# Linear-attention chunks 0 and 1 ahead of the first scores, their weight loads ahead of and between the stack loads

## The chip, the cores and the metric

The kernel runs on the 8 cores of one Trainium2 chip, one sequence of 512 tokens per core. Each core has TensorE (matmuls; PE in the rows), VectorE (DVE), ScalarE (ACT), GpSimd (POOL) and SyncE (SP), which here only issues DMAs. Every engine works through its own instructions in order and waits on semaphores for the others. The metric is the device time of the slowest core, in microseconds.

## The reference, cut to what matters

Two branches are computed from x and added to it: a linear attention over 32 heads of 64 (no softmax), and a transformer block with causal softmax attention over 16 heads of 16, followed by a mixture of 8 experts with the best two per token.

```
xn = layernorm(x)
# linear attention
q, k, v = relu(xn @ Wq), relu(xn @ Wk), xn @ Wv          # 32 heads of 64
kv = einsum('bhsd,bhse->bhde', k, v)
out = einsum('bhsd,bhde->bhse', q, kv) / clip(q . k.sum(2), 1e-6)
lin = out @ Wo + bo
# block with softmax attention and experts
xr = rmsnorm(xn, w_ln1)
h = softmax(causal(q2 @ k2.T / 4)) @ v2                  # 16 heads of 16
y = xn + h @ Wo2.T
moe = sum over the two best experts of Wd(silu(Wg z) * (Wu z)) * share, z = rmsnorm(y, w_ln2)
result = x + lin + y + moe
```

## The kernel before, in words

Every fp32 matrix is held as a high part in fp32r and a low part (what is left), and a product is three matmuls: high by high and the two mixed ones. So each result in PSUM leaves it twice: ScalarE writes the high part and VectorE the low part. Results stand in a ring of five PSUM banks; a matmul step may begin when the step five before it in the ring has been emptied.

**Linear attention** is cut into 8 chunks of 4 heads. A chunk has the steps `k` (2 on TensorE), `v` (2), `q` (2), `kv` (2), `kh` (no TensorE: ScalarE and VectorE split the summed kv), `o` (4), `oT` (2 transposes of o), and for each pair of chunks two `y` steps (the product with Wo). A chunk's weights are four pieces (k, v, q, o) of 256 KB. SyncE loads a piece into `raw_a` (line 358), ScalarE copies its high part to `Wa_hi` and GpSimd subtracts for `Wa_lo` (line 482); the two together are a `W` step. `raw_a` has one place for each piece, so the load of a piece of chunk c waits for the `W` of that piece of chunk c - 1.

**Softmax attention** starts with q and k of all heads (`qf`, `kf`), which wait for `x2T`, the transposed and scaled xn. They are stored to a DRAM scratch (`store_qk`, 8 stores of 256 KB) and read back as `qstack` and `kstack` (`stack_qk`, twice 16 DMAs, line 375), so that one matmul covers the three products of a score. Half b of the stacks (heads of half b) is needed by units 0 to 3 (b = 0) and from unit 4 on (b = 1) in each row of tiles. There are 32 score units (i, hp): i is the tile of queries, from 3 (512 keys) down to 0 (128 keys), hp a pair of heads. A unit is: `S` (4 matmuls to the one buffer `scores`, then the row maximum on VectorE, line 990), `E` (exponential on ScalarE, two instructions), `T` twice (transposes, emptied by ScalarE and VectorE) and `AV`. `S` of a unit waits for `E` of the unit before, since `scores` is one buffer.

After the last unit come `foT`, `yf`, the routing, and the blocks of the experts.

**What sets the order.** One string, `SCHEDULE`, lists the steps in the order in which all compute engines take them; each engine leaves out steps that it has no part in. SyncE's order is written out by hand: x, two pieces `load_f`, the norm weight `w1`, the pieces of chunk 0, then `bias`, `w2` and `raw_r` on one semaphore, and then

```
            store_qk(0)
            store_qk(1)
            stack_qk(0)
            stack_qk(1)
            load_chunk(1, 0, 3)
```

In `x2T`, ScalarE waits for `const_in`, which all four of w1, bias, w2 and raw_r must have reached.

The names in the rows: `Wa_hi<-raw_a` is the high copy of a `W` step; `kq_hi<-ring` that of k or q; `kv_rest` and `kv_sum` belong to `kv`, `kv_hi` and `kv_lo` to `kh`; `sc<-scores` is `E`; `pv<-ring` is `T`; `ring<-ident,sc` is `T` on TensorE; `mixed<-pv` is `AV`; `tokens<-ring` or `ring<-ident,tokens` belong to o and oT (the second also to foT).

Of the kernel before, what the change touches and what calls it, by code (L numbers as in the profile page):

```python
# [28 lines left out]
S, D = 512, 256  # L29
# [43 lines left out]
    k v v k q kv S kv E q kh S T T o E W W o o W o S AV T T k E oT k oT S T T W E v v AV AV W W S T T E kv W kv k  # L73
    S T E AV T q kh q S T T W k W E v v S AV T T o o E kv AV S o E o T T kv AV S T AV E oT k S T T T E oT q q S ew
    y AV AV E S kh W T T E T T v S E y AV AV W S W T T T E T k W AV S T T E W AV o o o S o E v T S T AV T T E kv
    kv S AV T E W T k S oT oT E AV q q T S kh T AV T T W E k o W S o W o o E AV AV S T T v E v T T S AV oT T E T
    oT AV kv kv S T T E q AV S AV T y E S T T y E T AV S T E T kh k W AV S W T T E k q S AV T T AV E v v S T T W E
    o o W o AV S o AV T E T kv T T kv AV W AV W W foT q foT kh q oT oT ws W yf yf o rms o o o xm v v k mT mT oT oT
    ws k logits y rank ew ws y top q ew scatter scatter kv kv q v scatter k scatter kh v scatter k scatter scatter
    scatter o o W ws o kv o kv ws q q kh oT oT W jT o o o o G jT U oT oT G jT ws hT y y U ew ew places ws ws dn hT  # L80
    ws res ws ws G dn jT jT U ew ws put ws G hT U ew ws dn ws put ew hT ws put
# [72 lines left out]
def program(nc, x, wa, wf, we, wr, w_ln1, w_ln2, bo, out, stack_store, x_places):  # L154
    with ExitStack() as ctx:
# [162 lines left out]
        constants, const_in, split_r = sem("constants"), sem("const_in"), sem("split_r")  # L318
        x_in, wf_in = [sem(f"x_in{t}") for t in range(NT)], [sem(f"wf_in{n}") for n in range(4)]
# [7 lines left out]
        CONSTANTS, CONST_IN = 25, 64  # L327
# [19 lines left out]
        def _(sp):  # L347
# [32 lines left out]
            for t in range(NT):  # L380
                sp.dma_start(xin[:, t], rows(x)[:, t]).then_inc(x_in[t], 16)
            load_f(0)
            load_f(1)
            sp.dma_start(w1[:], w_ln1).then_inc(const_in, 16)
            load_chunk(0, 0, 2)
            load_f(2)
            load_f(3)
            load_chunk(0, 2, 4)
            sp.dma_start(bias[:], bo.partition_broadcast(P)).then_inc(const_in, 16)
            sp.dma_start(w2[:], w_ln2.partition_broadcast(P)).then_inc(const_in, 16)  # L390
            sp.dma_start(raw_r[:], wr).then_inc(const_in, 16)
            store_qk(0)
            store_qk(1)
            stack_qk(0)
            stack_qk(1)
            load_chunk(1, 0, 3)
            for c in range(2, CH + 1):
                if c < CH:
                    load_chunk(c, 0, 3)
# [756 lines left out]
```

## Time and profile before

| what | value |
|---|---|
| time, median of 3 runs | 377.75 us (377.39 to 380.44) |
| profiled execution, slowest core (core 3) | span 375.7 us |
| the same execution, spans of all cores | 365.2 to 375.7 us |
| TensorE busy in it | 310.4 us, 83% |
| VectorE / ScalarE / GpSimd busy | 68% / 53% / 34% |
| data moved by DMA | 48.17 MB |

The span runs from a core's first to its last instruction; the time of a run also takes in what lies around it, about 2 us here if the profiled execution was like the median one. Busy time of TensorE is modelled, and overlaps small gaps between matmuls; gaps that the rows give as idle before an instruction are the ones that count.

### The profile page before, as it was taken

To read this page: it belongs to the slowest core of one execution; us is meant where nothing else is said; L and a number is where in the kernel's file an instruction comes from. 1 tells how busy PE (TensorE), PEld (TensorE's weight loads), DVE (VectorE), ACT (ScalarE), POOL (GpSimd) and SP (SyncE) were. 2 spreads that over 40 slices of the span, in tenths; PEclk is the share of its full clock that TensorE was granted. 3 is DMA by queue.
4 is the path that set the end of the run, shared out by engine and by line. 5 is a ranking of instruction groups with operands and counts; after the bars stand their busy time and mean duration, and the time that the engine had idled before them with its cause. 6 is when DMAs were issued, how large, how long until landed. Compare 5 with 4: busy or idle time off the path is not lost.

```text
span 375.7 us, 5808 instructions; the slowest of 8 cores (365.2 to 375.7 us)
## 1 busy us (share of the span) xinstructions
PE 310.4 (83%) x2253; PEld 268.9 (72%) x2253; DVE 255.8 (68%) x517; ACT 197.7 (53%) x385; POOL 127.0 (34%) x116
## 2 busy tenths in 40 slices
PE   1287449599999999999999999959987987787970
PEld 0267327588887888888988999948875876576760
DVE  4236616268788587778568996536679699999950
ACT  3325206477656674766466570335536577667730
POOL 5023100323300141130035400651057577787732
PEclk9869958799999999999999997967999899999997
DMA  7609999626993020120013030633468699899422
GB/s 109 199 20 263 127 127 128 150 84 153 143 115 128 30 82 32 31 84 2 2 56 85 22 148 0 201 114 57 168 224 244 207 281 292 294 278 250 142 30 28
DMA packets 23419, 48.17 MB, mean 128 GB/s; under 512 B 6368, under 2 KB 13536, under 8 KB 21472
## 3 DMA queue, kind: packets, MB, share of 16 engines
q1 hardware_dynamic: 18688, 21.18, 29.0%
q0 software_dynamic: 4704, 26.63, 24.6%
q8 instruction: 18, 0.29, 0.3%
q14 instruction: 9, 0.07, 0.1%
HBM read 40.02 MB, written 7.78 MB: 127 GB/s over the span
## 4 chain that ended last, share of the span: by engine, by line
PE 54%; DMA 16%; DVE 12%; SPq 7%; issue 4%; POOL 3%; ACT 2%; another core or an unknown queue 1%; POOLq 0%; ACTq 0%
PE ring L548 34%; DMA out<-raw_a,number_of 9%; DMA raw_a<-wa 6%; PE scores L646 5%; DVE Wa_lo L891 4%; SPq L375 4%; PE ring L655 4%; PE ring L611 3%; PE scores L649 2%; PE ring L555 2%; PE mixed L669 2%; DMA raw_r<-wr 2%; POOL kstack L522 1%; PE ring L614 1%; ACT Wa_hi L734 1%
## 5 line engine op out<-in xcount | busy, mean ns | idle before, releaser
L482 POOL TENSOR_TENSOR Wa_lo<-raw_a,Wa_hi 128x512 fp32r<-128x512 f32 x32 | 41.0, 1292 | 172.8 <-ACT Wa_hi L734 172.8
L548 PE MATMUL ring<-Wa_hi,xT_hi 128*128 128x256 f32 x128 | 38.7, 302 | 5.0 <-POOL Wa_lo L482 4.3
L734 ACT ACTIVATE pv<-ring 128x512 f16<-128x512 f32 (+4 forms) x66 | 26.6, 443 | 29.4 <-PE ring L655 26.3
L734 ACT ACTIVATE kq_hi<-ring 128x512 fp32r<-128x512 f32 x47 | 28.1, 597 | 25.8 <-PE ring L548 22.3
L548 PE MATMUL ring<-Wa_lo,xT_hi 128*128 128x256 f32 x128 | 37.1, 290 | 0.0
L548 PE MATMUL ring<-Wa_hi,xT_lo 128*128 128x256 f32 x128 | 37.0, 289 | 0.0
L990 DVE TENSOR_REDUCE minus_max<-scores 128x2 f32<-128x1024 f32 (+3 forms) x32 | 26.2, 820 | 13.8 <-PE scores L649 13.6
L531 POOL DMA_INDIRECT out<-raw_a,number_of x15 | 28.5, 1901 | 20.2 <-DMA out<-raw_a,number_of 19.8
L734 ACT ACTIVATE sc<-scores,minus_max 128x512 f32<-128x512 f32 (+3 forms) x64 | 30.3, 530 | 8.7 <-DVE minus_max L990 8.6
L646 PE MATMUL scores<-kstack,qstack 64*128 64x512 f32 (+3 forms) x64 | 27.1, 423 | 8.9 <-DMA kstack<-stack_store 8.5
L994 DVE TENSOR_TENSOR pv<-ring,pv 128x512 f16<-128x512 f32 (+3 forms) x64 | 28.7, 484 | 8.0 <-ACT pv L734 7.8
L548 PEld LDWEIGHTS ring<-Wa_hi,xT_hi 128*128 128x128 f32 x128 | 25.5, 199 | 5.5 <-POOL Wa_lo L482 4.6
L548 PEld LDWEIGHTS ring<-Wa_lo,xT_hi 128*128 128x128 f32 x128 | 25.5, 200 | 0.0
L548 PEld LDWEIGHTS ring<-Wa_hi,xT_lo 128*128 128x128 f32 x128 | 25.4, 198 | 0.0
L611 PE MATMUL ring<-v,kq_hi 128*128 128x260 f32 x64 | 19.9, 372 | 6.1 <-DVE kq_lo L941 6.1
L655 PE MATMUL ring<-ident,sc 128*128 128x128 f32 x160 | 23.5, 276 | 0.0
L734 ACT ACTIVATE Wa_hi<-raw_a 128x512 fp32r<-128x512 f32 x32 | 19.6, 633 | 7.0 <-DMA raw_a<-wa 6.3
L646 PEld LDWEIGHTS scores<-kstack,qstack 64*128 64x128 f32 x64 | 12.0, 187 | 15.6 <-DMA kstack<-stack_store 8.7
L555 PE MATMUL ring<-ident,tokens 128*128 128x128 f32 x88 | 13.9, 297 | 8.7 <-DVE tokens L919 8.1
L548 PE MATMUL ring<-kv_hi,kq_hi 128*128 128x130 f32 x64 | 17.9, 280 | 0.7 <-DVE kv_lo L891 0.7
L611 PEld LDWEIGHTS ring<-v,kq_hi 128*128 128x128 f32 x64 | 13.5, 216 | 6.7 <-DVE kq_lo L941 6.7
L548 PE MATMUL ring<-qstack,x2T_hi 128*128 128x512 f32 x32 | 13.4, 420 | 5.8 <-POOL kstack L522 2.9
(245 smaller groups left out, 986.1 us busy)
## 6 DMA issues: line engine op xcount, KB each, us to landing
raw_a<-wa SPq DMA_DIRECT2D x32, 256.0 KB, 3.3
raw_e<-we POOLq DMA_DIRECT2D x3, 1536.0 KB
pv<-we POOLq DMA_DIRECT2D x3, 1536.0 KB
tokens<-we POOLq DMA_DIRECT2D x2, 1536.0 KB
qstack<-stack_store SPq DMA_DIRECT2D x16, 128.0 KB, 11.9
kstack<-stack_store SPq DMA_DIRECT2D x16, 128.0 KB, 12.6
x_places<-zeros SPq DMA_DIRECT2D x1, 1920.0 KB, 18.9
raw_a<-x_places SPq DMA_DIRECT2D x15, 128.0 KB, 4.3
```

The lines of the kernel that those rows point to most:

```text
L375: sp.dma_start(to[at:at + FD, b * GP:(b + 1) * GP, :].bitcast(F32), heads).then_inc(stacks_in[b], 16)
L482: last = nc.gpsimd.tensor_tensor(chunk_weight(1, c, j).rearrange("p c n -> p (c n)"), raw_a[:, j, :], chunk_weight(0, c, j).rearrange("p c ...
L531: pool.indirect_dma_start(out=out, out_offset=bass.IndirectOffsetOnAxis(ap=number_of[:, j:j + 1], axis=0), in_=yb[:, j % YR], in_offset=No ...
L548: last = nc.tensor.matmul(to, left(a, c), right(b, c), start=n == 0, stop=n == len(pairs) - 1)
L555: last = nc.tensor.transpose(to[:, t * P:(t + 1) * P], src[:, t, c * P:(c + 1) * P], ident[:])
L611: last = nc.tensor.matmul(to[:, 0:4 * VW], left, v_both[:, t, :, heads, :], start=t == 0, stop=t == NT - 1)
L646: nc.tensor.matmul(scores[:, j, 0:(i + 1) * P], qstack[rows, hp, i * P:(i + 1) * P], kstack[rows, hp, 0:(i + 1) * P], start=True, stop=False)
L655: last = nc.tensor.transpose(to[:, kb * P:(kb + 1) * P], sc[:, slot, j, kb * P:(kb + 1) * P], ident[:])
L734: return nc.scalar.activation(to, src, func, **kw)
L891: return nc.vector.tensor_tensor(to, src, hi.bitcast(F32), ALU.subtract)
L990: last = nc.vector.tensor_reduce(minus_max[:, n % 2, :], scores[:, :, 0:(i + 1) * P], AX.X, ALU.max, negate=True)
L994: last = nc.vector.tensor_tensor(pT[1][:, slot, j, 0:(i + 1) * P], src[:, 0:(i + 1) * P], pT[0][:, slot, j, 0:(i + 1) * P], ALU.subtract)
```

## The change

There are three parts. (1) `SCHEDULE` is written anew up to the last eight score steps: chunks 0 and 1 are done whole before the first `S`, and the steps of chunks 2 to 5 stand between the score units in smaller portions. From `W T T W AV AV W foT` on the order is as it was. (2) On SyncE, w1 goes out ahead of the first `load_f`, with a semaphore of its own (`w1_in`), for which `x2T` now waits; raw_r gets one too. (3) The loads of chunk 1 (k, v, q) no longer stand behind the stacks: k stands ahead of the first stores, v between the stores, and q between the two halves of the stacks.

```
-    k v v k q kv S kv E q kh S T T o E W W o o W o S AV T T k E oT k oT S T T W E v v AV AV W W S T T E kv W kv k
...
+    k k v v W W q q kv kv W kh o o o o k k oT v oT v q q kv kv kh W W o o o o W oT oT S E S T T E S AV T W T E k S T W
+    T E k AV AV W S T v T E v S T kv E AV kv T S T k T E q S AV q T T ew E AV y S E kh T T W AV S v T AV y E S T W T T
...
-        CONSTANTS, CONST_IN = 25, 64
+        CONSTANTS, CONST_IN = 25, 32
...
             for t in range(NT):
                 sp.dma_start(xin[:, t], rows(x)[:, t]).then_inc(x_in[t], 16)
+            sp.dma_start(w1[:], w_ln1).then_inc(w1_in, 16)
             load_f(0)
             load_f(1)
-            sp.dma_start(w1[:], w_ln1).then_inc(const_in, 16)
             load_chunk(0, 0, 2)
             load_f(2)
+            load_chunk(0, 2, 3)
             load_f(3)
-            load_chunk(0, 2, 4)
+            load_chunk(0, 3, 4)
+            sp.dma_start(raw_r[:], wr).then_inc(raw_r_in, 16)
             sp.dma_start(bias[:], bo.partition_broadcast(P)).then_inc(const_in, 16)
             sp.dma_start(w2[:], w_ln2.partition_broadcast(P)).then_inc(const_in, 16)
-            sp.dma_start(raw_r[:], wr).then_inc(const_in, 16)
+            load_chunk(1, 0, 1)
             store_qk(0)
+            load_chunk(1, 1, 2)
             store_qk(1)
             stack_qk(0)
+            load_chunk(1, 2, 3)
             stack_qk(1)
-            load_chunk(1, 0, 3)
...
-                    act.wait_ge(const_in, CONST_IN)
+                    act.wait_ge(w1_in, 16)
...
                 if s == ("W", 0, 3):
+                    act.wait_ge(raw_r_in, 16)
```

On ScalarE, from the last weight copy of chunk 0 on. Before:

```order
L734 ACTIVATE Wa_hi<-raw_a 128x512 [waits raw_o_in]
L877 ACTIVATE WrT_hi<-raw_r 128x16
L734 ACTIVATE kq_hi<-ring 128x512 [waits pe_steps]
L734 ACTIVATE v<-ring 128x2x4x64 [waits constants,pe_steps] x2
L734 ACTIVATE kq_hi<-ring 128x512 [waits pe_steps] x2
L734 ACTIVATE kv_rest<-ring 128x130 [waits pe_steps] x2
L734 ACT_TABLE_LOAD
```

And now (`raw_k_in`, `raw_v_in`, `raw_q_in` are the landings of chunk 1's three pieces):

```order
L738 ACTIVATE Wa_hi<-raw_a 128x512 [waits raw_k_in]
L738 ACTIVATE Wa_hi<-raw_a 128x512 [waits raw_v_in]
L738 ACTIVATE kq_hi<-ring 128x512 [waits pe_steps] x2
L738 ACTIVATE kv_rest<-ring 128x130 [waits pe_steps] x2
L738 ACTIVATE Wa_hi<-raw_a 128x512 [waits raw_q_in]
L738 ACTIVATE kv_hi<-kv_sum 128x260 [waits dve_steps]
L738 ACTIVATE kq_hi<-ring 128x512 [waits pe_steps] x2
L738 ACTIVATE oT_hi<-ring 128x512 [waits pe_steps]
```

The three weight copies of chunk 1 stood behind the first exponentials; now the one that waits for the landing of piece q stands directly ahead of `kv_hi`, the high part of chunk 0's kv, without which chunk 0's `o` can't start.

On SyncE, the end of the stack loads. Before:

```order
L375 DMA qstack<-stack_store 16x4x512 [waits fqk_stored1]
L375 DMA kstack<-stack_store 16x4x512
...
L358 DMA raw_a<-wa 128x512 [waits pool_steps] x6
L358 DMA raw_a<-wa 128x512
```

And now, from the last stores to the second half of the stacks (16 stack DMAs stand on either side of the second raw_a row):

```order
L359 DMA raw_a<-wa 128x512 [waits pool_steps]
L366 DMA stack_store<-tokens 128x512 [waits dve_steps]
L366 DMA stack_store<-tokens 128x512 x3
L376 DMA qstack<-stack_store 16x4x512 [waits fqk_stored0]
L376 DMA kstack<-stack_store 16x4x512
...
L359 DMA raw_a<-wa 128x512 [waits pool_steps]
L376 DMA qstack<-stack_store 16x4x512 [waits fqk_stored1]
L376 DMA kstack<-stack_store 16x4x512
```

Piece v of chunk 1 moved ahead of the second group of stores; piece q moved from behind all 32 stack DMAs to behind the first 16.

On TensorE, around the first scores. Before, `S` of the first unit stood between the two kv steps of chunk 0:

```order
L611 MATMUL ring<-v,kq_hi 128x260
L646 MATMUL scores<-kstack,qstack 128x512 [waits constants,stacks_in0]
L649 MATMUL scores<-mask,ident 128x128
L646 MATMUL scores<-kstack,qstack 128x512
L649 MATMUL scores<-mask,ident 128x128
L611 MATMUL ring<-v,kq_hi 128x260
```

And now, behind chunk 1's oT:

```order
L559 MATMUL ring<-ident,tokens 128x128 x7
L650 MATMUL scores<-kstack,qstack 128x512 [waits constants,stacks_in0]
L653 MATMUL scores<-mask,ident 128x128
L650 MATMUL scores<-kstack,qstack 128x512
L653 MATMUL scores<-mask,ident 128x128
L650 MATMUL scores<-kstack,qstack 128x512 [waits act_steps]
L653 MATMUL scores<-mask,ident 128x128
L650 MATMUL scores<-kstack,qstack 128x512
L653 MATMUL scores<-mask,ident 128x128
L659 MATMUL ring<-ident,sc 128x128 x8
```

The first two units' scores now stand next to each other, with no step of a chunk between them.

## Rows read from the trace of the kernel before

**Rows 1.** The page: its first line, and landing of w1 (DMA, KB, us)

```profile
span 375.7 us, 5808 instructions; the slowest of 8 cores (365.2 to 375.7 us)
w<-w_ln SPq DMA_DIRECT2D x1, 1.0 KB, 7.7
```

**Rows 2.** Timeline, first transposed inputs: start, us, engine, line, what, idle before it

```profile
16.84 0.69 ACT L734 ACTIVATE x2T_hi<-ring,w 128x512 fp32r<-128x512 f32 x1 [4.66 <-DMA raw_r<-wr]
19.97 0.80 PE L548 MATMUL ring<-x2T_hi,F_hi 128*128 128x512 f32 x1 [7.67 <-DVE x2T_lo L926]
```

**Rows 3.** Stretches: busy us (x count) of PE, PEld, DVE, ACT, POOL; PEclk, DMA, GB/s

```profile
12.30:19.97 7.67, 0.00 (x1) 0.00 (x1) 2.83 (x5) 2.27 (x4) 1.27 (x1) 0.70 0.42 118
19.97:25.15 5.18, 5.18 (x12) 4.16 (x13) 0.69 (x1) 0.60 (x1) 0.00 (x0) 0.50 0.00 0
52.59:59.32 6.73, 6.35 (x19) 4.26 (x19) 1.67 (x3) 2.88 (x5) 0.00 (x0) 0.50 1.06 128
66.75:71.09 4.34, 0.01 (x2) 0.01 (x1) 0.00 (x0) 1.27 (x3) 1.33 (x2) 0.87 0.65 173
71.09:76.40 5.31, 5.31 (x25) 5.31 (x26) 2.06 (x4) 3.82 (x7) 2.42 (x2) 0.50 0.57 137
77.57:202.38 124.81, 124.40 (x1125) 107.62 (x1125) 93.13 (x210) 78.08 (x185) 24.84 (x20) 1.00 0.36 71
```

**Rows 4.** DMAs by tile: last stack DMAs of each half, then chunk 1's three pieces

```profile
L375 SPq DMA_DIRECT2D kstack<-stack_store x1: 423/423/423, 40.2 to 40.2; - x1
DMA to landing us min/median/max: 12.4/12.4/12.4
...
L375 SPq DMA_DIRECT2D kstack<-stack_store x1: 423/423/423, 47.6 to 47.6; - x1
DMA to landing us min/median/max: 20.9/20.9/20.9
...
L358 SPq DMA_DIRECT2D raw_a<-wa x3: 428/428/429, 48.1 to 49.0; - x3
DMA to landing us min/median/max: 20.9/21.1/22.0
```

**Rows 5.** Timeline: where chunk 0 starts and where TensorE or ScalarE waited

```profile
33.37 0.28 PE L548 MATMUL ring<-Wa_hi,xT_hi 128*128 128x256 f32 x1
42.92 0.36 PE L611 MATMUL ring<-v,kq_hi 128*128 128x260 f32 x1 [1.51 <-DVE kq_lo L941]
52.59 0.79 PE L646 MATMUL scores<-kstack,qstack 64*128 64x512 f32 x1 [8.49 <-DMA kstack<-stack_store]
69.06 1.30 ACT L734 ACTIVATE Wa_hi<-raw_a 128x512 fp32r<-128x512 f32 x2 [5.60 <-DMA raw_a<-wa]
71.09 0.58 PE L548 MATMUL ring<-Wa_hi,xT_hi 128*128 128x256 f32 x1 [4.33 <-POOL Wa_lo L482]
```

**Rows 6.** Chain that ended last: TensorE's work by step (start, us, engine, line, count)

```profile
77.20 0.44 PE ring L555 x4
79.69 2.86 PE ring L548 x24
91.24 2.77 PE ring L548 x12
102.86 1.29 PE ring L548 x12
```

**Rows 7.** Timeline: a score unit's first matmul and its exponentials, for i = 3, 2, 1

```profile
56.71 1.28 ACT L734 ACT_TABLE_LOAD   x1
88.68 0.50 PE L646 MATMUL scores<-kstack,qstack 64*128 64x512 f32 x1
91.27 1.27 ACT L734 ACTIVATE sc<-scores,minus_max 128x512 f32<-128x512 f32 x2 [0.27 <-DVE minus_max L990]
105.48 0.44 PE L646 MATMUL scores<-kstack,qstack 64*128 64x384 f32 x1
107.64 1.05 ACT L734 ACTIVATE sc<-scores,minus_max 128x384 f32<-128x384 f32 x2 [2.20 <-DVE minus_max L990]
140.81 0.38 PE L646 MATMUL scores<-kstack,qstack 64*128 64x256 f32 x1
142.59 0.84 ACT L734 ACTIVATE sc<-scores,minus_max 128x256 f32<-128x256 f32 x2 [2.02 <-DVE minus_max L990]
```

**Rows 8.** Timeline, VectorE and ScalarE on the way from kv to o

```profile
59.63 0.43 ACT L734 ACTIVATE kv_hi<-kv_sum 128x260 fp32r<-128x260 f32 x1
60.39 0.42 DVE L891 TENSOR_TENSOR kv_lo<-kv_sum,kv_hi 128x260 fp32r<-128x260 f32 x1
```

More of the change, by code:

```diff
@@ L72 @@
 SCHEDULE = """
-    k v v k q kv S kv E q kh S T T o E W W o o W o S AV T T k E oT k oT S T T W E v v AV AV W W S T T E kv W kv k
[L74 to L81, printed above, removed]
+    k k v v W W q q kv kv W kh o o o o k k oT v oT v q q kv kv kh W W o o o o W oT oT S E S T T E S AV T W T E k S T W
+    T E k AV AV W S T v T E v S T kv E AV kv T S T k T E q S AV q T T ew E AV y S E kh T T W AV S v T AV y E S T W T T
+    W E S k AV AV W E S W T T o E T o T S o E AV o AV S T v T T kv E T kv AV S W T T k E AV oT S E oT T S q T AV q T T
+    E kh S AV W T E k T S o E AV W T S o T AV W T T o E S o E AV AV v S T v T E oT T T oT S AV kv T E kv T AV q S T y
+    T E y AV S AV kh T E k S T W T E W T AV k S T q E T v AV S v T T W E S AV o T T o AV E W S T o T E o AV S kv AV T
+    kv E T W T T W AV AV W foT q foT kh q oT oT ws W yf yf o rms o o o xm v v k mT mT oT oT ws k logits y rank ew ws y
+    top q ew scatter scatter kv kv q v scatter k scatter kh v scatter k scatter scatter scatter o o W ws o kv o kv ws
+    q q kh oT oT W jT o o o o G jT U oT oT G jT ws hT y y U ew ew places ws ws dn hT ws res ws ws G dn jT jT U ew ws
+    put ws G hT U ew ws dn ws put ew hT ws put
 """
@@ L318, in program @@
         constants, const_in, split_r = sem("constants"), sem("const_in"), sem("split_r")
+        w1_in, raw_r_in = sem("w1_in"), sem("raw_r_in")
         x_in, wf_in = [sem(f"x_in{t}") for t in range(NT)], [sem(f"wf_in{n}") for n in range(4)]
```

## The prediction

> **What bounds the kernel now.** I began with the stretches. From 77.57 to 202.38 us, where the score units run, TensorE is busy 124.40 of 124.81 us at clock 1.00 [rows 3]: that stage is bound by TensorE. So what can be gained lies ahead of it, and there the timeline's idle times are read one by one. There are three long ones. TensorE sits 7.67 us until 19.97, because ScalarE held `x2T` for 4.66 us until raw_r, the last of four small loads, had landed [rows 2]. It waits 8.49 us for the first half of the stacks until 52.59, and 4.33 us until 71.09 for chunk 1's weights, for whose landing ScalarE waits 5.60 us [rows 5]. After each of the three the granted clock is 0.50 (1.2 GHz) for a while: 5.2, 6.7 and 5.3 us [rows 3]. Work done in such a stretch takes twice as long, so they cost about 2.6, 3.4 and 2.6 us.
>
> The second thing to see is the transfer queue. The last stack DMA of half 0 goes out at 40.2 and lands 12.4 us later, at 52.6; that of half 1 goes out at 47.6 and lands at 68.5; the three weight pieces issued from 48.1 on land 20.9 to 22.0 us later, at 69.0 to 71.0, right behind it [rows 4]. So 16 stack DMAs take 16 us (68.5 - 52.6), about 1.0 us each, and what SyncE issues behind them lands behind them.
>
> **The change part by part.** Times are of the profiled core, whose span is 375.7 us [rows 1] against a median of 377.75: I add 2.05 for what lies around it. The order from foT on is the same, and every load there waits for work that moves with it, so I count the shift of foT, at 202.38 before, and take that of the end to be the same.
>
> (a) *x2T waits for w1 alone.* w1 was issued at 3.6 and landed within 7.7 us [rows 1], by 11.3; it now goes out earlier. x2T then starts at 16.84 - 4.66 = 12.2, and TensorE 3.13 us later as before (19.97 - 16.84), at 15.3: 4.7 us sooner. The clock had fallen in that idle time (0.70 from 12.30 to 19.97 [rows 3]) and TensorE's history until 15 us is unchanged, so I take 5.2 to 6.7 us at 1.2 GHz again, up to 0.8 us more lost than before; bounds 3.9 to 6 us of gain (the upper end if the clock stays up). I take 4.3. Chunk 0 starts at 33.4 - 4.3 = 29.1, and the stores and stacks move with it.
>
> (b) *Loads.* Piece k of chunk 1 goes out in a quiet time. Piece v stands ahead of the second stores and costs the queue about 0.7 us: the three pieces landed 20.9 us to 22.0 us after issues 0.5 us apart, which gives that spacing. Half 0 of the stacks is in at 52.6 - 4.3 + 0.7 = 49.0. Piece q, behind it, lands at 49.7. Half 1 is in at 52.6 - 4.3 + 1.4 + 16 = 65.7, and chunk 2's pieces by 68.
>
> (c) *The new wait.* Chunk 0's k, v, q and kv are, on TensorE, k or v 1.43 each (24 matmuls in 2.86), q 1.39 (12 in 2.77) [rows 6], kv 1.0 (from 42.92 [rows 5]). Before, six of them and two waits took from 33.37 to 43.95. Now eight do: 29.1 + 10.6 + 2.4 less 1.4, since the second q covers the wait of 1.51: to 40.7. Then ScalarE has the W step of piece q ahead of `kv_hi`, and that piece lands at 49.7. Queued behind it are kv_hi, all of chunk 1's high parts and the first exponentials; TensorE's next step, chunk 0's o, waits for kv_lo. The high copy of a W step takes 0.65 (1.30 for two) [rows 5], kv_hi and kv_lo take 0.43 and 0.42 [rows 8]: o starts at 51.0. TensorE has idled 10.3 us, as long as it did before for the stacks. The cover that the change wants to use, chunk 1's matmuls, stands behind the wait.
>
> (d) *From there to the first score.* o (8 steps, 1.29 for two), k and v (4 at 1.43), q (2), kv (2), oT (4 at 0.44) [rows 6]: 5.2 + 5.7 + 2.8 + 2.0 + 1.8 = 17.5, with the small gaps between unlike steps 18.2. The clock will have fallen, as before 52.59: 3.0 us more (2.6 to 3.4). Chunk 1's kv has nothing of TensorE's behind it, so its way through ScalarE and VectorE is bare: four operations of 0.28 to 0.46 us, 1.8 us by the two in [rows 8]; likewise o to oT, 1.4 us. First S at 51.0 + 18.2 + 3.0 + 3.2 = 75.4, where it was 52.59.
>
> (e) *The score stage.* Before it took 202.38 - 52.59 = 149.8 us. The wait of 4.33 and the clock (3.4 + 2.6) are out of it: 139.5 of work. Gone from it are the second kv and q of chunk 0, its o and oT, and all of chunk 1 before y: 3 kv, 3 q, 8 o, 4 k or v, 4 oT at the prices of (c) and (d), with gaps 20.7. That leaves 118.8. A unit, however, can't be shorter than its chain from S to the end of E: 3.9 us for i = 3 (88.68 to 92.54), 3.2 for i = 2, 2.6 for i = 1 [rows 7]. I added TensorE's work between each S and the next in the new order. Before, one unit of 32 fell short, by 0.3. Now the first two, with 1.1 and 2.0 us, fall short by 4.7, and the table load of 1.28 [rows 7] is bare as well; further on seven are short (2.3, 2.0, 3.1, 2.9 us for i = 2, 1.6, 2.0 for i = 1, and one more by almost nothing), together 4.4. VectorE's queue delays a few row maxima: I take 1 (0 to 6, see below). The sum is 118.8 + 4.7 + 1.3 + 4.4 + 1.0 = 130.2, and foT starts at 205.6, 3.2 us later; of that I take off 0.5, as the smallest shortfalls overlap with waits already counted. **Forecast: 377.75 + 2.7 = 380.4 us.**
>
> The three idle times thus go, but one as long is put in, and four short ones: -4.3 (start), -12.8 (stacks and weights) - 6.0 (clock), +10.3 +3.0 (new wait and its clock), +3.2 +6.0 +4.4 +1.0 (bare chains), less 2 that chunk 0 waited for kv before: +2.8, and with the overlap +2.3 to +2.7.
>
> *A rule against (b).* The rows show completions in the order of issue: 52.6, 68.5, then 69.0 to 71.0 [rows 4]. The Trainium skill, page "DMA: Bandwidth & Descriptors", section "Queues, rings and completion order", says that completion on one issuing engine's queue need not follow the order of issue, as each of the 16 rings goes on by itself. By that rule piece q could land before the half stack ahead of it; by the rows it can't by more than a fraction of a microsecond, since a ring takes its own descriptors in order, which the page says as well. It is rival A.
>
> **Rivals.**
> *A: piece q lands early.* Then nothing holds kv_hi; o starts at 42.5, and the clock stays up. The first S is at 42.5 + 18.2 + 3.2 = 63.9, but ScalarE now meets chunk 2's pieces at about 58 us, and they land at 68 behind half 1, so the exponentials start 3 us late. foT is at 63.9 + 3 + 130.2 = 197.1: 372.5 us. For it: the rule. Against it: all three landings of [rows 4].
> *B: the score stage packs better* than I add up: the short units overlap with the surplus of their neighbours, the clock in (a) recovers at once. Without the 4.4, the 1.0 and 1.5 at the start: 373.5 to 376, middle 375.
> *C: VectorE's queue.* A row maximum stands behind low parts, o and y of VectorE, each 0.6 to 1.2 us; every microsecond that it is late is one for the next S where the unit has no surplus. VectorE was busy 93.13 of 124.81 us with 4.3 us per unit [rows 3]; now there is 3.7 per unit (118.8 / 32), in which it has its own 2.9 or more for i = 3. At 0.7 us late in 10 of the units the price is 7; with a second fall of the clock in the bare start (an idle time of 4.34 us brought it down before [rows 3], here it is 4) 2.6 more: 384 to 390, middle 386. It makes the kernel slower by over 1% from 1.1 us in all beyond my sum on.
> *D: the start does not move*, because another load than raw_r holds x2T: 384.5. Against it: the idle time names raw_r, and w1 has landed by 11.3.
>
> **How the numbers follow.** Forecast case 0.45 (378 to 384), A 0.12, B 0.18, C 0.20, D 0.05. A difference under 1% (3.8 us) is about what a measurement of this kernel can't tell from no change. Faster by over 1% (under 374.0): A and a little of B, 0.16. Slower (over 381.5): C, D and 0.12 of the forecast case's upper part, 0.36. Within: 0.48. The range leaves out the lower half of A and the top of C: 372 to 387.
>
> **What would show it.** Right: TensorE starts qf at about 15.3; ScalarE waits some 9 us for a landing of raw_a until about 50, ahead of kv_hi, and TensorE's longest idle time ends with kv_lo at about 51; the first S is at 75; S of units 2 and 3 come about 5 and 4 us after the one before; foT at about 205. Wrong: no such wait on raw_a (A), an S stage of under 126 us (B), or row maxima that start over 0.5 us after their scores in many units (C). What would break the whole sum is a tail that does not move with foT.

## The result, and the profile after

The changed kernel takes 419.05 us (median of 4 runs, 416.29 to 420.63) where the kernel before takes 379.10 (4 runs, 377.39 to 381.16). The ratio is 1.102, with a 95% interval of 1.093 to 1.112: slower by a tenth, and 32 us above the upper end of the predicted range. In some executions the cores of one half of the chip run at a lower clock, whatever the kernel: the medians here are over all executions, the ratios over undisturbed ones alone, and a run below has no ratio where too few were undisturbed.

The kernel before was timed beside every set of runs, and its median was 377.67 to 379.10 us each time, so that times of different sets can be compared to about 1.5 us.

The page's first line, and the granted clock in 40 equal slices of the span, each digit in tenths of full speed (2.4 GHz):

```profile
span 414.5 us, 5808 instructions; the slowest of 8 cores (404.9 to 414.5 us)
...
PEclk9899659658999699875999569998699989998997
```

The profiled core is core 3 again, so the stretches can be compared one by one. The chain up to the first score went as the prediction had it. Timeline of the start (start, us, engine, line, what, idle before it), against [rows 2]:

```profile
12.38 0.68 ACT L738 ACTIVATE x2T_hi<-ring,w 128x512 fp32r<-128x512 f32 x1
...
15.50 0.50 PE L552 MATMUL ring<-x2T_hi,F_hi 128*128 128x512 f32 x1 [2.43 <-DVE x2T_lo L931]
```

ScalarE no longer waits ahead of `x2T`, and TensorE starts 4.5 us sooner. Landings, against [rows 4]: piece q of chunk 1, and the last stack DMA of half 1:

```profile
L359 SPq DMA_DIRECT2D raw_a<-wa x1: 422/422/422, 35.8 to 35.8; - x1
...
DMA to landing us min/median/max: 14.3/14.3/14.3
...
L376 SPq DMA_DIRECT2D kstack<-stack_store x1: 423/423/423, 43.3 to 43.3; - x1
...
DMA to landing us min/median/max: 22.8/22.8/22.8
```

The piece lands at 50.1, the half at 66.0. The timeline between shows what waits for the piece, against [rows 5] and [rows 8]:

```profile
39.21 0.33 PE L615 MATMUL ring<-v,kq_hi 128*128 128x260 f32 x1
...
50.09 0.63 ACT L738 ACTIVATE Wa_hi<-raw_a 128x512 fp32r<-128x512 f32 x1 [10.23 <-DMA raw_a<-wa]
50.63 0.40 ACT L738 ACTIVATE kv_hi<-kv_sum 128x260 fp32r<-128x260 f32 x1
51.06 1.28 DVE L896 TENSOR_TENSOR kv_lo<-kv_sum,kv_hi 128x260 fp32r<-128x260 f32 x1 [10.71 <-ACT kv_hi L738]
...
52.49 0.45 PE L552 MATMUL ring<-kv_hi,kq_hi 128*128 128x130 f32 x1 [12.95 <-DVE kv_lo L896]
```

ScalarE sits 10.23 us in front of the weight copy, `kv_hi` stands behind it, and TensorE idles 12.95 us. Then the stretches, against [rows 3] (us, busy us and count of PE, PEld, DVE, ACT, POOL, PEclk, DMA share, GB/s): from o to the first score, the whole score stage, and the three longest pieces at half clock in or around it:

```profile
52.50:79.00 26.50, 23.28 (x140) 22.12 (x140) 11.43 (x34) 7.70 (x15) 3.74 (x3) 0.76 0.71 123
79.00:241.60 162.60, 142.52 (x1086) 117.71 (x1085) 93.29 (x198) 80.50 (x186) 21.91 (x18) 0.83 0.24 50
74.90:95.40 20.50, 14.69 (x67) 10.62 (x67) 9.50 (x16) 8.79 (x14) 2.68 (x3) 0.50 0.14 37
136.40:143.20 6.80, 5.47 (x40) 4.46 (x40) 1.65 (x2) 2.30 (x6) 1.51 (x2) 0.50 0.28 78
180.70:197.80 17.10, 17.00 (x90) 14.44 (x91) 8.16 (x22) 5.29 (x13) 2.54 (x2) 0.50 0.11 31
```

Here the sum broke. The stage has 1086 matmuls instead of 1238 and yet takes 162.5 us (79.0 to 241.6) instead of 149.8. Its mean clock is 0.83, which with the two levels of 1.00 and 0.50 means about 55 us at 1.2 GHz. Before, the same stage from 77.57 on stood at 1.00 throughout [rows 3]. The waits of TensorE in it (engine, line, waited for: us in total, times, longest):

```profile
PE scores L650 <- ACT sc L738: 17.1, 13, 2.7
PE mixed L673 <- DVE pv L999: 1.3, 2, 0.8
```

In the kernel before, the same view of its stage has this wait once, with 0.4 us:

```profile
PE scores L646 <- ACT sc L734: 0.4, 1, 0.4
```

So thirteen times `S` waits for `E` of the unit before. The timeline of unit (1, 1) shows why, and it is not the exponential's own length:

```profile
166.26 0.38 PE L650 MATMUL scores<-kstack,qstack 64*128 64x256 f32 x1 [0.89 <-ACT sc L738]
...
167.81 0.68 DVE L995 TENSOR_REDUCE minus_max<-scores 128x2 f32<-128x512 f32 x1
...
172.47 0.60 ACT L738 ACTIVATE kq_hi<-ring 128x512 fp32r<-128x512 f32 x1 [1.30 <-PE ring L552]
172.96 0.66 ACT L738 ACTIVATE pv<-ring 128x256 f16<-128x256 f32 x2
173.49 0.85 ACT L738 ACTIVATE sc<-scores,minus_max 128x256 f32<-128x256 f32 x2
...
174.39 0.38 PE L650 MATMUL scores<-kstack,qstack 64*128 64x256 f32 x1 [1.53 <-ACT sc L738]
```

The row maximum is ready at 168.49. The exponential runs at 173.49, 5.0 us later, since two `kq_hi` and three `pv` stand ahead of it on ScalarE, and the last of these empty matmuls that TensorE does just before the next `S`. TensorE finishes them, has nothing left, and waits for ScalarE to empty the last one and then do E.

To compare kernels I split the stage (first `S` to `foT`, core 3) in three: TensorE's instructions at the spacing that each kind has at full clock; what those in half-clock stretches take beyond that; and the rest, idle. Part of what is called idle here is no wait that the profile names: it names those of 0.15 us and more. Their sum is the column "waits named"; the other 8 to 14 us, in every order, are shorter pauses and wider spacing. "E behind row max" is the time from the end of the row maximum to the start of E, summed over 31 units, and the last column counts the units in which the next `S` starts within 0.1 us of the end of E.

| kernel | time us | first S | stage | work | half clock adds | idle | waits named | E behind row max | S right at E's end |
|---|---|---|---|---|---|---|---|---|---|
| before | 379.10 | 52.6 | 149.8 | 127.6 | 6.8 | 15.4 | 5.1 | 17.7 | 1 |
| after | 419.05 | 79.0 | 162.5 | 108.2 | 25.0 | 29.3 | 19.9 | 38.5 | 14 |

The work fell by 19.4 us as reckoned, half clock added 18.2 more, and idle time 13.9 more. Cores 0, 5 and 7 of the same execution read 161.6, 160.6 and 164.4 for the stage and 23.5, 22.0 and 27.6 for the half clock, so this is no matter of one core. From `foT` on the two orders are the same; from there to the end it took 172.9 us, and 173.3 before: that part moved as a block.

The theory tested below is thus: **E's place in ScalarE's order**, together with uneven portions of chunk work, leaves TensorE short idle times ahead of `S`, and these pull the clock down. Call *cover* what TensorE has to do between the last matmul that ScalarE must empty ahead of E and the next `S`. The rivals are that the clock falls for another reason (the long wait at 40 to 52 us, the work ahead of the stage), and that VectorE's row maxima are late.

### The profile page after: what moved, and what is told of

Read it like the earlier page. It is cut to its first block, busy times and chain, and to the rows that moved or that the text cites. A ratio compares the mean times of both kernels' runs of the same rounds, so it can differ in the third digit from the quotient of the medians.

```text
span 414.5 us, 5808 instructions; the slowest of 8 cores (404.9 to 414.5 us)
## 1 busy us (share of the span) xinstructions
PE 333.2 (80%) x2253; PEld 285.8 (69%) x2253; DVE 257.3 (62%) x517; ACT 198.5 (48%) x385; POOL 127.8 (31%) x116
## 4 chain that ended last, share of the span: by engine, by line
PE 51%; DMA 22%; DVE 10%; ACT 9%; SPq 3%; issue 3%; another core or an unknown queue 1%; POOL 1%; POOLq 0%
PE ring L552 31%; DMA out<-raw_a,number_of 16%; PE scores L650 6%; DMA raw_a<-wa 3%; PE ring L659 3%; ACT sc L738 3%; PE ring L615 3%; PE scores L653 2%; PE ring L559 2%; SPq L376 2%; DMA sc<-wf 2%; PE mixed L673 2%; ACT pv L738 2%; PE ring L618 1%; ACT kq_hi L738 1%
## 5 line engine op out<-in xcount | busy, mean ns | idle before, releaser
L650 PE MATMUL scores<-kstack,qstack 64*128 64x512 f32 (+3 forms) x64 | 30.2, 472 | 17.1 <-ACT sc L738 17.1
L552 PE MATMUL ring<-Wa_hi,xT_hi 128*128 128x256 f32 x128 | 41.1, 321 | 0.7 <-DVE tokens L978 0.7
L552 PE MATMUL ring<-Wa_hi,xT_lo 128*128 128x256 f32 x128 | 38.8, 303 | 0.0
L535 POOL DMA_INDIRECT out<-raw_a,number_of x15 | 29.1, 1941 | 20.3 <-DMA out<-raw_a,number_of 19.8
L552 PE MATMUL ring<-kv_hi,kq_hi 128*128 128x130 f32 x64 | 21.0, 328 | 15.6 <-DVE kv_lo L896 15.6
L650 PEld LDWEIGHTS scores<-kstack,qstack 64*128 64x128 f32 x64 | 13.4, 210 | 25.4 <-ACT sc L738 20.3
L659 PE MATMUL ring<-ident,sc 128*128 128x128 f32 x160 | 29.8, 308 | 0.7 <-ACT sc L738 0.7
L552 PEld LDWEIGHTS ring<-Wa_hi,xT_hi 128*128 128x128 f32 x128 | 27.5, 215 | 1.0 <-DVE tokens L978 0.9
L552 PEld LDWEIGHTS ring<-Wa_lo,xT_hi 128*128 128x128 f32 x128 | 27.5, 215 | 0.0
L552 PEld LDWEIGHTS ring<-Wa_hi,xT_lo 128*128 128x128 f32 x128 | 27.2, 213 | 0.0
L552 PEld LDWEIGHTS ring<-kv_hi,kq_hi 128*128 128x128 f32 x64 | 15.2, 237 | 16.1 <-DVE kv_lo L896 16.1
L738 ACT ACTIVATE Wa_hi<-raw_a 128x512 fp32r<-128x512 f32 x32 | 19.8, 631 | 10.2 <-DMA raw_a<-wa 10.2
L559 PE MATMUL ring<-ident,tokens 128*128 128x128 f32 x88 | 15.3, 317 | 9.5 <-DVE tokens L924 8.1
L659 PEld LDWEIGHTS ring<-ident,sc 128*128 128x128 f32 x160 | 20.4, 157 | 2.1 <-ACT sc L738 1.1
```

Of the source, the lines that this page charges most:

```text
L535: pool.indirect_dma_start(out=out, out_offset=bass.IndirectOffsetOnAxis(ap=number_of[:, j:j + 1], axis=0), in_=yb[:, j % YR], in_offset=No ...
L552: last = nc.tensor.matmul(to, left(a, c), right(b, c), start=n == 0, stop=n == len(pairs) - 1)
L559: last = nc.tensor.transpose(to[:, t * P:(t + 1) * P], src[:, t, c * P:(c + 1) * P], ident[:])
L650: nc.tensor.matmul(scores[:, j, 0:(i + 1) * P], qstack[rows, hp, i * P:(i + 1) * P], kstack[rows, hp, 0:(i + 1) * P], start=True, stop=False)
L659: last = nc.tensor.transpose(to[:, kb * P:(kb + 1) * P], sc[:, slot, j, kb * P:(kb + 1) * P], ident[:])
L738: return nc.scalar.activation(to, src, func, **kw)
```

## The experiments

**The loads alone.** The changed SyncE order and `w1_in`, with the order of steps of the kernel before.

```
 SCHEDULE = """
-    k k v v W W q q kv kv W kh o o o o k k oT v oT v q q kv kv kh W W o o o o W oT oT S E S T T E S AV T W T E k S T W
+    k v v k q kv S kv E q kh S T T o E W W o o W o S AV T T k E oT k oT S T T W E v v AV AV W W S T T E kv W kv k
...
```

> SyncE's part alone: x2T waits for w1 alone and chunk 1's k, v, q are loaded ahead of and between the stacks, with the order of steps of the kernel before. Theory (the loss is in the order of steps of the score stage, not in the loads): TensorE's first products start 4 to 5 us sooner, the stack half 0 lands 3.5 us sooner, and the wait of 4.3 us for chunk 1's weights and the fall of the clock behind it (2.6 us) go: 7 to 11 us faster than before, 368 to 372. Rival (the loads between the stacks delay the scores or the tail): no faster than before, 379 or more.

Measured: 369.95 us (368.33 to 372.46, 5 runs) against 378.99 beside it, ratio 0.9745 (0.965 to 0.984). First `S` at 49.0, stage 142.0: work 127.7, half clock 3.8, idle 10.5. The stage by windows:

```profile
49.00:191.00 142.00, 141.56 (x1237) 121.49 (x1238) 103.96 (x233) 88.96 (x203) 28.59 (x23) 0.98 0.45 83
```

So this part is a gain of 2.5%: the start is 4 us sooner, and the wait for chunk 1's weights is gone from the stage. Behind its first `S`, TensorE has one named wait left in the whole stage:

```profile
PE scores L650 <- ACT sc L738: 0.4, 1, 0.4
```

The whole loss comes with the order of steps.

**The order alone.** The new order with SyncE's order and `const_in` of before. The diff is against the changed kernel, with the places where the SyncE lines differ:

```
             load_f(3)
-            load_chunk(0, 3, 4)
+            load_chunk(0, 2, 4)
...
             stack_qk(0)
-            load_chunk(1, 2, 3)
             stack_qk(1)
+            load_chunk(1, 0, 3)
```

> The new order of steps alone, with SyncE as before. Chunk 1's piece q lands at 71 instead of 50, so chunk 0's o starts 20 us later than in the changed kernel, and x2T 4 us later. Theory: the score stage takes about 160 us again, and the time is 435 to 445. Rival (the loads are to blame): the score stage is back near 135 us, and the time is near 415.

Measured: 442.12 us (438.43 to 443.00), ratio 1.165 (1.149 to 1.181). With all of chunk 1's pieces behind the stacks, ScalarE and then TensorE wait for them:

```profile
70.62 1.32 ACT L734 ACTIVATE Wa_hi<-raw_a 128x512 fp32r<-128x512 f32 x2 [30.69 <-DMA raw_a<-wa]
...
75.67 0.45 PE L548 MATMUL ring<-kv_hi,kq_hi 128*128 128x130 f32 x1 [30.65 <-DVE kv_lo L891]
```

The first `S` is at 102.3, and the stage takes 161.9, with 23.2 of half clock and 31.4 of idle. This is what was expected. The stage starts 23 us later than in the changed kernel and is as long: what makes it long lies inside it.

**The new order, each E moved up.** All kept where it is, only each `E` as far ahead as the two transposes of an earlier unit and the row maximum allow.

```
-    ... AV T W T E k S T W T E k AV AV W S T v T E v S T kv E AV kv T S T k T E q S AV q T T ew E AV y S
+    ... AV T W T E k S T W T E k AV AV W S T E v T v S T E kv AV kv T S T E k T q S AV E q T T ew AV y S
```

> The changed kernel with the exponential (E) of each unit moved up in the list of steps, as far as the row maximum ahead of it is hidden (at most 0.75 to 1.4 us of TensorE's work between S and E where that can be had); nothing else moves. TensorE's work behind E and ahead of the next S goes from 36 to 66 us in all, from under 1 us in 13 units to 7. Theory (in the changed kernel E stands too late: it waits on ScalarE behind the emptying of steps that TensorE does just before the next S, and the next S then waits for E with nothing to cover it, and these waits pull the clock down): the score stage falls from 162 to 135 to 145 us and the time to 395 to 404. Rival 1 (too little work is left for each unit, wherever E stands): under 5 us faster. Rival 2 (the clock falls because the die works harder): no change in the half clock stretches.

Measured: 416.67 us (412.29 to 421.46, 6 runs). In the profiled execution, at 413.15, cores 0, 3 and 7 read a stage of 150.5 to 150.7, and the other five 154.9 to 156.2, where the eight cores of the changed kernel read 158.5 to 164.4. On core 3 half clock adds 13.5 instead of 25.0, E starts 14.1 us behind the row maxima instead of 38.5, but idle is 29.5 as it was:

```profile
PE scores L651 <- ACT sc L739: 13.3, 10, 2.8
```

The expectation missed: 12 us of the stage on core 3 and 8.2 in the mean of the cores (161.9 to 153.6), not 20 or more; by the time, 2.4 us less, rival 1 was right. The mean of the eight core spans fell by as much as the stage, from 411.2 to 403.1. That the time shows less of it is because the slowest core sets it, and there (core 5) the stage gave 5.7 us and what follows it took 175.5 us, where core 3, the slowest of the changed kernel, took 172.9. With E right behind the row maximum, `S` still follows the end of E within 0.1 us in 11 units. Several of these are units in which the new order has less work in all than the chain from `S` to the end of E takes. So E's place is part of the cause. The uneven portions are held to be the rest, which the leveled run below tests.

**The old order, E moved back.** The reverse: the kernel before, in 13 units E put directly ahead of the next `S`.

```
-    k v v k q kv S kv E q kh S T T o E W W o o W o S AV T T k E oT k oT S T T W E v v AV AV W W S
+    k v v k q kv S kv q kh E S T T o W W o o W o E S AV T T k E oT k oT S T T W E v v AV AV W W S
```

> The kernel before, with E moved to just ahead of the next S in the 13 units in which the changed kernel has under 1 us of work behind it; nothing else moves, all chunk steps stay spread as before. Theory (E too late): TensorE waits 1.5 to 2.3 us before S in each of the 13, and the clock falls in the score stage as it does in the changed kernel: 20 to 40 us slower than before, 400 to 420. Rival 1 (too little work for each unit): within 5 us of before, since the work between two S is the same.

Measured: 407.28 us (401.90 to 413.85), ratio 1.063 (1.053 to 1.073). The portions are as before, and nothing runs ahead of the first scores. Yet the stage went from 149.8 to 177.1: idle 24.3 instead of 15.4, and half clock 25.3 instead of 6.8. Its waits and its window:

```profile
PE scores L647 <- ACT sc L735: 16.6, 10, 3.6
```

```profile
52.80:229.90 177.10, 160.42 (x1237) 138.47 (x1238) 105.92 (x233) 90.25 (x203) 28.59 (x23) 0.86 0.40 71
```

Ten waits for E with 16.6 us, almost those of the changed kernel (13 with 17.1), and as much half clock. That shows the mechanism without chunks 0 and 1 ahead, without the long wait, and without uneven portions.

**Piece q ahead of the stacks.** The changed kernel, one load moved:

```
             store_qk(1)
+            load_chunk(1, 2, 3)
             stack_qk(0)
-            load_chunk(1, 2, 3)
             stack_qk(1)
```

> The changed kernel, with the load of chunk 1's piece q ahead of both halves of the stacks instead of between them. Theory (the prediction's term (c), ScalarE held for a landing at 50 ahead of kv_hi): chunk 0's o starts at 42 to 43 instead of 52, the clock does not fall in that place, the first S comes 7 to 12 us sooner or, where it meets chunk 2's pieces at 68, the first exponential 5 to 8 us sooner; 408 to 414 us. Rival (this wait is covered by others): within 3 us of 419.

Measured: 410.44 us (408.33 to 415.64) against 378.28, ratio 1.087 (1.075 to 1.098), 8.6 us below the changed kernel. The wait of 12.95 us for `kv_lo` is 2.60:

```profile
43.03 0.30 PE L552 MATMUL ring<-kv_hi,kq_hi 128*128 128x130 f32 x1 [2.60 <-DVE kv_lo L896]
```

o starts at 43.0 instead of 52.5, the first `S` at 67.8 instead of 79.0. The stage stays at 161.6 (160.8 to 167.5 on the eight cores), with 22.8 of half clock. The wait that the prediction found costs about what it said, 9.5 us at o and 8.6 in the time, and has nothing to do with the slow stage behind it.

**Filling the idle time.** The changed kernel with five more 512-column matmuls (65 in all, into a bank that is overwritten later; their result is used by nobody) ahead of the wait of each `S` that follows one of 13 units:

```
+                    if n and UNITS[n - 1] in LATE:
...
+                        for _ in range(5):
+                            nc.tensor.matmul(bank(following), F[0][:, 2, 0, 0:P], F[0][:, 2].rearrange("p c d -> p (c d)"),
+                                             start=True, stop=True)
                     if n:
                         w.on("act", ("E", *UNITS[n - 1]))
```

> The changed kernel, with five extra matmuls of 512 columns (1.2 us at full clock, results never used) ahead of the wait of each S that follows one of the 13 units with under 1 us of work behind E. They lie where TensorE would idle. Theory (part of the loss is the clock, which falls because of those idle times): the half clock time in the score stage falls from 52 to 60 us to under 30, and the time falls by 5 to 15 us, to 404 to 414, though TensorE has 15 us more to do. Rival 1 (the clock falls through load and not idleness): more half clock time, slower by up to 15 us. Rival 2 (the clock costs little as the engine waits anyway): same clock or better, within 4 us of 419.

Measured: 416.12 us (411.05 to 418.16), ratio 1.096 (1.082 to 1.109). The stage on core 3:

```profile
81.00:234.40 153.40, 142.06 (x1151) 115.00 (x1150) 93.23 (x198) 80.04 (x186) 21.86 (x18) 0.96 0.26 53
```

With 14.0 us more of TensorE's work (122.2 instead of 108.2) the stage is 9.1 us shorter. Half clock adds 6.5 instead of 25.0, and idle is 24.6 instead of 29.3. Cores 0, 5 and 7 read 9.3, 6.6 and 16.6 for the half clock, where they had 23.5, 22.0 and 27.6. The waits for E are ten with 7.1 us, where they were thirteen with 17.1:

```profile
PE scores L658 <- ACT sc L746: 7.1, 10, 1.5
```

Nothing else was changed, so the clock is low because of the idle times, and gives more back than the useless work costs. The stage is 6.2 us shorter in the mean of the eight cores (161.9 to 155.6). The time shows only 3 us of it, outside the 404 to 414 expected and by its number rival 2's, and its interval and that of the changed kernel overlap: that filling pays in the time is not shown, that it brings the clock back is. The Trainium skill, page "TensorE: Matmul & The Clock Gate", section "A second HAM failure mode: psum-queue depth-cycling", says that frequent short idle times between groups of matmuls can make the clock swing between its two levels. The rows here agree: 0.83 with them, 0.96 with part of them filled.

**The new order, leveled.** Chunks 0 and 1 ahead as in the changed kernel; behind them the chunk steps dealt so that each unit has enough of them (4.3, 3.7, 3.1 and 2.6 us for i = 3 to 0), and E always right behind the pair of transposes:

```
-    ... W oT oT S E S T T E S AV T W T E k S T W T E k AV AV W S T v T E v S T kv E AV kv T S
+    ... W oT oT S E W k W k W v S T T E v kv S T T E kv AV S T T E k AV q S T T E q AV ew S
```

> The changed kernel with the same chunks 0 and 1 ahead of the first S, and the same chunk steps behind it, but dealt out so that each unit gets at least 4.3, 3.7, 3.1, 2.6 us of TensorE's work for i = 3, 2, 1, 0 where there is enough, and with E directly behind the T pair of the unit before. Theory (the loss is in the uneven portions and in E's place, not in having two chunks ahead): the score stage takes 118 + 12 to 20 = 130 to 138 us with little half clock time, and the time is 382 to 392. Rival (with two chunks ahead there is too little work left for 32 units): still over 400.

Measured: 389.56 us (387.5 to 413.9, 6 runs), ratio 1.033 (1.019 to 1.047), 29 us below the changed kernel with the same steps ahead. First `S` at 79.3, stage 133.6:

```profile
79.30:213.00 133.70, 124.72 (x1086) 104.75 (x1086) 91.75 (x198) 81.16 (x186) 22.94 (x19) 0.96 0.26 60
```

```profile
PE scores L651 <- ACT sc L739: 4.1, 7, 1.1
```

The same 1086 matmuls are 28.9 us quicker, 19.5 of them half clock and 9.5 idle. E starts 3.4 us behind the row maxima in sum, and no wait for it is over 1.1 us.

**Less ahead, leveled.** Loads as in the run with piece q first, chunk 0 and k of chunk 1 ahead, the rest dealt out.

```
-    k k v v W W q q kv kv W kh o o o o k k oT v oT v q q kv kv kh W W o o o o W oT oT S E W k W k W v S T T E
+    k k v v W W q q kv kv W kh o o o o k k S E oT v oT v S T T E q q S T T E kv AV kv kh W W o S T T E o AV o
```

> Loads as in e5, and only as much ahead of the first S as the wait for stack half 0 hides: chunk 0 up to o, and k of chunk 1. The rest is dealt out as in e7. Theory: first S at about 50, score stage 130 + 5 to 8 us, foT at 185 to 189: 361 to 367 us, faster than loads_only (370). Rival (the dealing has a fault of its own, as ScalarE's order differs): 370 or more.

Measured: 384.68 us (381.78 to 387.52, 6 runs). A miss by some 20 us. The first `S` came at 52.8 as meant, but the stage took 153.1, with 12.5 of half clock. Two of its waits:

```profile
68.86 0.30 PE L552 MATMUL ring<-kv_hi,kq_hi 128*128 128x130 f32 x1 [1.87 <-DVE kv_lo L896]
...
79.25 1.12 PE L559 MATMUL ring<-ident,tokens 128*128 128x128 f32 x4 [1.35 <-DVE tokens L978]
```

My dealing looked at the amount of work in a unit and not at what its steps wait for. kv, kh and o, or o and oT, of one chunk stood next to each other, and between them TensorE waits 1.9 and 1.4 us. The half clock of 17 us that begins at 69.5 comes right behind the first. That explains a part of the miss only. Against the leveled run (133.6) the stage has 11.5 us more of TensorE's work, 7.0 more of half clock and 1.0 more of idle. I had put 5 to 8 us for the first of these three and nothing for the second, and had counted from 130.

**Leveled, and piece q first.** Both repairs of the changed kernel together: the diffs of the two runs above.

> The changed kernel with both repairs seen so far: the chunk steps dealt evenly over the units with the exponential right behind its transposes (as in the leveled run, 389.6 us, first S 79.3, stage 133.6), and piece q of chunk 1 loaded ahead of the stacks (which alone brought the first S forward by 11 us and the time down by 8.6). If the two costs are separate places of the path, they add: first S at 68 to 69, stage 132 to 137, foT at 201 to 205, time 377 to 383 (389.6 less 8.6 is 381), no faster than the kernel before. Rival: the faster start only brings the exponentials against the later loads of the stacks and of chunk 2 (half 1 of the stacks lands at 66, chunk 2's pieces at 68, and W copies of ScalarE wait for them), so that it is given back: first S at 68, stage 140 or more, time 387 or more.

Measured: 379.48 us (376.61 to 382.54, 4 runs) against 377.67. First `S` at 70.3, stage 132.5, `foT` at 202.8:

```profile
70.30:202.80 132.50, 123.55 (x1085) 103.82 (x1084) 91.69 (x198) 82.78 (x189) 26.52 (x22) 0.97 0.29 67
```

The two costs add, as separate places of the path do: 29.5 and 8.6 us off 419.05 are 380.9. They bring the changed kernel to where the one before stands, and no further. Work of 19.6 us was taken out of the stage, and the stage (132.5) is only 9.5 us shorter than with the old order and the same loads (142.0), for idle time is 21.0 instead of 10.5; meanwhile the first `S` starts 21.3 us later.

**E earlier in four units of the old order, and the loads alone again.**

```
-    ... S ew y AV AV E S kh ...      ... o W o o E AV AV S ...
+    ... S ew E y AV AV S kh ...      ... o W o E o AV AV S ...
```

> The loads of the change with the order of the kernel before (369.95 us in its run), and the exponential moved up in the four units in which TensorE has under 1 us of work between it and the next S (2.3, 1.5, 0.1, 0.2: now 3.6, 1.1, 2.9, 3.2 us). By the theory that TensorE's work behind E is what hides it, each of the four spares up to the time of E and its way, 1.5 to 2.6 us for i = 2 to 0, if it is bare today; the stage of the loads run had 11 us of idle in 142, of which these four can hold 4 to 6. Expected: stage 136 to 140, time 365 to 368. Rival: idle in the stage comes from row maxima and from W copies, not from E, and moving four E does nothing or costs a little, since y or o stand behind it on ScalarE: 369 to 372.

> The loads of the change with the order of the kernel before, run again beside the two others so that these can be compared on one chip: 368 to 372 us, and 0.97 to 0.98 of the kernel before. Rival: its gain was one of a single set of runs, and the ratio is 0.99 or more here.

Measured: 369.74 us (368.14 to 373.94, 7 runs), ratio 0.976 (0.967 to 0.985), and 370.96 us (363.42 to 372.81, 8 runs), against 377.67. The stage is 141.9 to 142.1 on all eight cores of the first, as in the loads run to a tenth. In the second, the same program again, core 3 reads 148.2 (the other seven 141.9 to 142.1), since the low clock around its wait for the stacks lasted 30.7 us instead of 13.7: one core's stage can be 6 us off by the clock alone. I had expected 136 to 140 for the first, and the rival was right in its number. The reason is plain afterwards: the steps that E was moved past (`y`, `AV`, `o`) give ScalarE nothing to do, so every engine's own order is unchanged and this is the program of the loads run. It served as a repeat. It also corrects my count. The expectations above count cover from E's place in the string (68.4 us before, 36.4 after; under 1 us in 4 and 13 units). Counted from the last step ahead of E that ScalarE empties, as it must be, it is 83.7 us before with no unit under 1 us, and 44.6 us after with 11; 60.9 with 9 for E moved back, 69.8 with 1 for the leveled order. No conclusion turns round, but the four units that seemed bare before never were.

The stages side by side (core 3, columns as above):

| kernel | time us | first S | stage | work | half clock adds | idle | waits named | E behind row max | S right at E's end |
|---|---|---|---|---|---|---|---|---|---|
| loads alone | 369.95 | 49.0 | 142.0 | 127.7 | 3.8 | 10.5 | 0.4 | 11.5 | 1 |
| order alone | 442.12 | 102.3 | 161.9 | 107.4 | 23.2 | 31.4 | 20.3 | 38.5 | 15 |
| E moved up | 416.67 | 80.8 | 150.5 | 107.5 | 13.5 | 29.5 | 17.4 | 14.1 | 11 |
| old order, E back | 407.28 | 52.8 | 177.1 | 127.5 | 25.3 | 24.3 | 16.6 | 50.7 | 10 |
| piece q first | 410.44 | 67.8 | 161.6 | 108.1 | 22.8 | 30.7 | 20.3 | 35.5 | 14 |
| filler | 416.12 | 81.0 | 153.4 | 122.2 | 6.5 | 24.6 | 11.1 | 33.8 | 11 |
| leveled | 389.56 | 79.3 | 133.6 | 108.3 | 5.5 | 19.8 | 8.8 | 3.4 | 9 |
| less ahead, leveled | 384.68 | 52.8 | 153.1 | 119.8 | 12.5 | 20.8 | 9.3 | 5.3 | 5 |
| leveled, q first | 379.48 | 70.3 | 132.5 | 108.1 | 3.3 | 21.0 | 8.7 | 4.1 | 9 |

## Why the prediction was wrong

The forecast of 380.4 us missed by 39, and its range by 32.

- *(a) The start.* Right: 15.5 us for 15.3, `k` of chunk 0 at 27.9 for 29.1. The 1.2 us between come from the clock: it fell for 3.4 us (mean 0.86 from 16.0 to 27.9), where I had put 5.2 to 6.7.
- *(b) Loads.* Right: half 0 of the stacks in at 48.3 (49.0 predicted), piece q at 50.1 (49.7), half 1 at 66.0 (65.7), chunk 2's pieces by 68.7 (68). Piece q landed between the halves, in the order of issue, so rival A is out.
- *(c) The new wait.* Right in place and size: ScalarE waits 10.2 us for piece q ahead of `kv_hi`, o starts at 52.5 (51.0). TensorE idles 12.95 us, not 10.3, since kv was done 1.1 us earlier and `kv_lo` took 1.28 us instead of 0.42. The run with piece q first gives 9.5 us of it back at o.
- *(d) To the first score.* 79.0 for 75.4. Besides the 1.5 us of (c), the stretch from 52.5 to 79.0 has a mean clock of 0.76, so 12.7 us at half clock that cost up to 6.4, where I had put 3.0. The gaps and bare chains were overcounted by 1.3.
- *(e) The score stage.* This step failed: 162.5 us where the prediction put 130.2. Its work was right (19.4 us less for 20.7). What stood in it for idle time was about 22 us, 11 carried over and 11.4 of bare chains, and is 29.3: 7 us. What stood in it for the clock was nothing, and is 25.0. The first two units were short of work as forecast (the second and third `S` come 4.6 and 5.5 us behind the one before, for 5 and 4).

Two suppositions failed inside (e). The first is in the sentence that a unit can't be shorter than its chain from `S` to the end of E: I compared TensorE's work from `S` to `S` with that chain, as if E ran as soon as its row maximum was there. In ScalarE's queue it stands behind the emptying of steps that TensorE does later in the unit, and runs 38.5 us after the maxima in sum. Work that lies *ahead* of E in this sense does not cover it. That is what the old order, E moved back, shows by itself: +27 us from 13 moved steps. The second is that I kept the stage at full clock, having just read three times in [rows 3] that an idle time of 4 to 8 us brings half clock. I took short waits to be harmless for it. They are not, when many follow each other: the filler run shows it, and in the leveled run 19.5 of the 28.9 us won are clock.

Rival C had the right side and the wrong mechanism. Row maxima do start over 0.3 us after their scores in 10 units, and 7.2 us after them summed over all 32; but before it was 10 units as well, and 6.6 us. It is E, not the maximum, that came late, and C priced only one fall of the clock at the start. With E right behind its maximum and the clock nearly held, the leveled run has a stage of 133.6 for the 130.2 forecast. That the leveled kernel with piece q first takes 379.48 us, close to the 380.4 forecast, is chance: its first `S` is 5 us sooner than was forecast for the changed kernel, since another load goes first.

Idle time is 20 us in both leveled orders and 10.5 in the old order with the same loads. The named waits make nearly all of that difference: 8.8 and 8.7 us against 0.4. In the last one they are 3.6 for E, 2.2 for `v`, 2.1 for `pv` and 0.8 for `tokens`, so in the leveled string some steps still stand too close behind those that they wait for.

What stays open: why the waits fall only from 19.9 to 17.4 us when each E is moved up, though half clock is nearly halved; that the units with too little work hold them there is argued and not shown by itself. The old order with other amounts of chunk work ahead of the first score wasn't tried.

The loads alone are the version that beats both kernels: 369.95, 369.74 and 370.96 us in three sets, with ratios of 0.975 and 0.976 to the kernel before in the first two; the medians of the third stand at 0.982.

## What to carry to other kernels

When one engine's next step waits for an operation of another engine, count as cover only the work that stands behind what that other engine must finish *ahead of* the operation in its own queue; the sum of work between two such steps says nothing. Short waits in a row are to be priced with the clock: here thirteen of 1.3 us, 17 us in all, cost 18 us more by it. Moving work out of this stage, which TensorE bounds, gained only where the units that stayed kept their cover. And the part of a change that touches only the loads is worth timing by itself.

## What the runs showed of the hardware

- **Short idle times bring 1.2 GHz.** In the changed kernel no wait in the stage is over 2.7 us, yet 57 of 162 us are at 0.50 on core 3; with matmuls put into part of the gaps it is 13 us, and in the leveled order 10.
- **DMAs of one queue landed in the order of issue**, here 16 stack DMAs, a weight piece, and 16 more, the stack DMAs mostly 1.0 us apart. The one exception among these and the stores ahead of them is a q stack DMA that landed 0.4 us ahead of the last store issued before it.
- **VectorE beside GpSimd.** `kv_lo`, a subtraction of two SBUF tiles, took 1.28 us while GpSimd did `Wa_lo` (50.80 to 52.06), where alone it takes 0.42 [rows 8]; with piece q first it took 1.17, again beside a `Wa_lo`. On core 3 of all kernels here there are 13 of them that began with 0.41 us or more of a `Wa_lo` still to run. All ended 0.28 or 0.29 us after it did, and took 0.70 to 1.28 us. The four that began ahead of the `Wa_lo` took 0.42, and so did those beside GpSimd's `x_places`. So a `kv_lo` that comes second seems to wait for the whole `Wa_lo`:

```profile
50.80 1.26 POOL L486 TENSOR_TENSOR Wa_lo<-raw_a,Wa_hi 128x512 fp32r<-128x512 f32 x1 [13.21 <-ACT Wa_hi L738]
```

```profile
L896 DVE TENSOR_TENSOR kv_lo<-kv_sum,kv_hi x8: 418/426/1282, 51.1 to 298.9; 128x260 fp32r<-128x260 f32 x8
```

The Trainium skill, page "GPSIMD Engine Reference", section "1. Specifications", says that GpSimd shares its SBUF interfaces with VectorE, and names VectorE instructions with two SBUF inputs among those that contend. The two rows agree.
